# Two-layer latent attention kernel: GpSimd splits cut in pieces, h in PSUM, scalar operands for single columns, second-half loads between weight chunks

## What was changed

GpSimd's (and in one place VectorE's) lo subtractions are issued as several smaller instructions with one increment at the end. The feed-forward's h is written back over the up product in PSUM. Products of single columns take the second column as a scalar operand. The Sinkhorn inverse of the first turn lies in a PSUM bank. VectorE takes 3 Sinkhorn steps before it waits for h_hi, and 12 (formerly 16) after h_lo, up to chunk 7. The second half's features and query weights, formerly issued in one go ahead of the weight chunks 3 to 10, are issued between them, one after every chunk or so.

```diff
+HALF_OPS = NORMS
-STEP_FIRST = {EARLY + i: i * STEP_OPS * STEPS for i in range(3)}
+STEP_FIRST = {EARLY + i: i * HALF_OPS for i in range(3)}
...
 def split_chunk(nc, pool, keep, b, c):
-    nc.gpsimd.tensor_tensor(keep["c_lo"][:, slot, :, 0:n], keep["raw"][:, :, 0:n],
-                            keep["c_hi"][:, slot, :, 0:n].bitcast(F32), ALU.subtract).then_inc(keep["chunk_ready"], 1)
+    for k in range(NK):
+        last = nc.gpsimd.tensor_tensor(keep["c_lo"][:, slot, k, 0:n], keep["raw"][:, k, 0:n],
+                                       keep["c_hi"][:, slot, k, 0:n].bitcast(F32), ALU.subtract)
+    last.then_inc(keep["chunk_ready"], 1)
...
-        self.marginal, self.inverse = (keep[k][:, part, :] for k in ("marginal", "inverse"))
+        self.marginal, self.inverse = keep["marginal"][:, part, :], inverse
...
-        sk = Sinkhorn(keep, 0, 0, EARLY)
+        sk = Sinkhorn(keep, 0, 0, EARLY, ps[0:T, M0 + 1, 0:4 * EARLY].rearrange("p (b n) -> p b n", n=4))
...
-                        nc.vector.tensor_tensor(to[:, :], a[:, :], c[:, :], ALU.mult).then_inc(hyper, 1)
+                        nc.vector.tensor_scalar(to[:, :], a[:, :], c[:, :], None, ALU.mult).then_inc(hyper, 1)
...
-SIDE_EARLY, SIDE_MORE, SIDE_FEED = 12, (1, 7, 8, 11), 16
+SIDE_EARLY, SIDE_MORE, SIDE_FEED = 12, (1, 7, 8, 11), 12
+SIDE_BETWEEN = 3
...
+        self.sk = Sinkhorn(keep, 1, EARLY, B, keep["inverse"][:, :, :])
...
     def split_features(self, engine, ops, b, c):
-        ops.tensor_tensor(self.c_lo[:, c, :, 0:n], self.feats[:, self.slot(b), :, f0:f0 + n],
-                          self.c_hi[:, c, :, 0:n].bitcast(F32), ALU.subtract).then_inc(self.c_ready, 1)
+        for k in range(NK):
+            for i in (slice(0, n // 2), slice(n // 2, n)):
+                last = ops.tensor_tensor(self.c_lo[:, c, k, i], self.feats[:, self.slot(b), k, f0 + i.start:f0 + i.stop],
+                                         self.c_hi[:, c, k, i].bitcast(F32), ALU.subtract)
+        last.then_inc(self.c_ready, 1)
...
     # newton_steps and softmax_bias: tensor_tensor -> tensor_scalar for one column
...
     # split_weights: the 128x1024 subtraction in four, the 128x512 one in two
+        for part in [(j, slice(i, i + 2)) for j in range(2) for i in range(0, NK, 2)]:
...
+        for at in range(CHUNK_IN, CHUNK_ALL, D // 2):
...
     def scalar_feed_forward(self, act, half):
-            nc.scalar.activation(self.h_hi[0:n, i % H_RING, :], self.h[0:n, i % 2, :], ACT.Copy).then_inc(self.h_hi_ready, 1)
+            nc.scalar.activation(self.h_hi[0:n, i % H_RING, :], self.inside(i, n), ACT.Copy).then_inc(self.h_hi_ready, 1)
...
+    def inside(self, i, n):
+        return self.ps[0:n, self.G0 + 2 * (i % 2) + 1, 0:HALF]
...
     def vector_feed_forward(self, dve, half):
-            nc.vector.tensor_tensor(self.h[0:n, i % 2, :], ps[0:n, self.G0 + 2 * (i % 2) + 1, 0:HALF], self.h[0:n, i % 2, :],
-                                    ALU.mult).then_inc(self.h_ready, 1)
+            nc.vector.tensor_tensor(self.inside(i, n), self.inside(i, n), self.h[0:n, i % 2, :], ALU.mult).then_inc(self.h_ready, 1)
+            if half == 0:
+                self.beside(dve, SIDE_BETWEEN)
             dve.wait_ge(self.h_hi_ready, i + 1)
-            nc.vector.tensor_tensor(self.h_lo[0:n, i % H_RING, :], self.h[0:n, i % 2, :], self.h_hi[0:n, i % H_RING, :].bitcast(F32),
+            nc.vector.tensor_tensor(self.h_lo[0:n, i % H_RING, :], self.inside(i, n), self.h_hi[0:n, i % H_RING, :].bitcast(F32),
                                     ALU.subtract).then_inc(self.h_lo_ready, 1)
             if half == 0:
                 self.chunk = f
-                self.beside(dve, SIDE_FEED)
+                self.beside(dve, SIDE_FEED if f < MIX_CHUNKS[0] else 4 * NORMS)
...
     def gate_up(self, pe, half, f):
-            pe.wait_ge(self.h_ready, i - 1)
+            pe.wait_ge(self.h_lo_ready, i - 1)
...
 def feed_half(t, half):
         def _(sp):
             if half == 0:
-                for c in range(NSB):
-                    t.load_features(sp, HB, c)
-                sp.dma_start(t.wq1_hi[:, :, :].bitcast(F32), io["wq1_hi"]).then_inc(t.wq1_in, 16)
                 sp.wait_ge(t.y_done, Y_OPS * HB)
-                sp.dma_start(t.yn[:, :, :].bitcast(F32), io["wq1_lo"]).then_inc(t.wq1_in, 16)
-                ...
-            t.sync_feed_forward(sp, half)
+            for f in range(RAW_RING, NFC):
+                t.reload_weights(sp, NFC * half + f)
+                if half == 0 and f % 2 == 0 and f // 2 - 2 < NSB:
+                    t.load_features(sp, HB, f // 2 - 2)
+                if half == 0 and f == 3:
+                    sp.dma_start(t.wq1_hi[:, :, :].bitcast(F32), io["wq1_hi"]).then_inc(t.wq1_in, 16)
+                if half == 0 and f == 5:
+                    sp.dma_start(t.yn[:, :, :].bitcast(F32), io["wq1_lo"]).then_inc(t.wq1_in, 16)
+                if half == 0 and f in (7, 9):
+                    ...
+                    sp.dma_start(t.wk1_lo[i].bitcast(F32), io["wk1_lo"][:, part, :]).then_inc(t.wk1_in, 16)
```

More of the change, by code:

```diff
@@ L112 @@
 STEP_OPS = 2
-STEP_FIRST = {EARLY + i: i * STEP_OPS * STEPS for i in range(3)}
-assert 3 * NORMS <= 3 * STEP_OPS * STEPS
+HALF_OPS = NORMS
+STEP_FIRST = {EARLY + i: i * HALF_OPS for i in range(3)}
+assert HALF_OPS % 3 == 0 and HALF_OPS <= STEP_OPS * (STEPS - 1)
 MIX_GROUPS, MIX_STEP = (0, 11, 22), 4
@@ L156, with __init__ @@
 class Sinkhorn:
-    def __init__(self, keep, turn, first, last):
+    def __init__(self, keep, turn, first, last, inverse):
         part, n = slice(first, last), last - first
@@ L942, in newton @@
                     dve.wait_ge(hyper, HYPER_OPS * b + (op + 3))
-                    nc.vector.tensor_tensor(result[:, :], root[:, :], newton_t[:, :], ALU.mult).then_inc(hyper, 1)
+                    nc.vector.tensor_scalar(result[:, :], root[:, :], newton_t[:, :], None, ALU.mult).then_inc(hyper, 1)
                     dve.wait_ge(hyper, HYPER_OPS * b + (op + 4))
@@ L1023, in norm_op @@
                 def norm_op(b, s, i):
-                    op = STEP_FIRST[b] + STEP_OPS * s + i if isinstance(b, int) and b in STEP_FIRST else 3 * NORMS
-                    if op < 3 * NORMS:
+                    if isinstance(b, int) and b in STEP_FIRST and STEP_OPS * s + i < HALF_OPS:
+                        op = STEP_FIRST[b] + STEP_OPS * s + i
                         sk.norm_part(nc, dve, op // 3, op % 3, op // 3)
@@ L1378, in __init__ @@
         self.y_copied, self.y_turned, self.out_ready, self.stored = (sem(n) for n in ("yT", "y_turned", "out_ready", "out"))
-        self.sk = Sinkhorn(keep, 1, EARLY, B)
+        self.sk = Sinkhorn(keep, 1, EARLY, B, keep["inverse"][:, :, :])
         self.side = self.side_ops()
@@ L1474, in softmax_bias @@
         dve.wait_ge(self.top_ready, b + 1)
-        nc.vector.tensor_tensor(top[:, :], top[:, :], qbk, ALU.add).then_inc(self.shifted, 1)
+        nc.vector.tensor_scalar(top[:, :], top[:, :], qbk, None, ALU.add).then_inc(self.shifted, 1)
         beside(dve, 1)
         dve.wait_ge(self.shifted, 2 * b + 1)
-        nc.vector.tensor_tensor(top[:, :], qbk, top[:, :], ALU.subtract).then_inc(self.shifted, 1)
+        nc.vector.tensor_scalar(top[:, :], top[:, :], -1.0, qbk, ALU.mult, ALU.add).then_inc(self.shifted, 1)
         beside(dve, 1)
@@ L1623, in newton_steps, with times @@
     def newton_steps(self, dve, part):
[L1624 to L1628, removed]
+        nc, newton, root, var = self.nc, self.newton[:, part], self.root[:, part], self.var[:, part]
+        def times(to, a, c):
+            if part.stop - part.start == 1:
+                self.link(dve, nc.vector.tensor_scalar(to, a, c, None, ALU.mult))
+            else:
+                self.link(dve, nc.vector.tensor_tensor(to, a, c, ALU.mult))
+        times(newton, root, root)
+        times(newton, newton, var)
+        self.link(dve, nc.vector.tensor_scalar(newton, newton, -0.5, 1.5, ALU.mult, ALU.add))
+        times(self.rstd[:, part], root, newton)
     def var_count(self, b):
@@ L1813, in split_weights, with reload_weights @@
         pool.wait_ge(self.w_hi_ready, 2 * n + 1)
-        self.nc.gpsimd.tensor_tensor(self.inner(lo)[:, :, :, 0:rows], self.inner(raw)[:, :, :, 0:rows],
-                                     self.inner(hi)[:, :, :, 0:rows].bitcast(F32), ALU.subtract).then_inc(self.w_ready, 1)
+        for part in [(j, slice(i, i + 2)) for j in range(2) for i in range(0, NK, 2)]:
+            last = self.nc.gpsimd.tensor_tensor(self.inner(lo)[:, part[0], part[1], 0:rows], self.inner(raw)[:, part[0], part[1], 0:rows],
+                                                self.inner(hi)[:, part[0], part[1], 0:rows].bitcast(F32), ALU.subtract)
+        last.then_inc(self.w_ready, 1)
         pool.wait_ge(self.w_hi_ready, 2 * n + 2)
[L1817 to L1824, removed]
+        for at in range(CHUNK_IN, CHUNK_ALL, D // 2):
+            last = self.nc.gpsimd.tensor_tensor(lo[0:rows, at:at + D // 2], raw[0:rows, at:at + D // 2],
```

(18 more changed lines are left out.)

## What the kernel has to compute

```python
x = x + tanh(g_xattn[0]) * gqa_attention(layernorm(x), ctx)   # 16 heads, 4 kv heads, head size 96, keys = context + latents
x = x + tanh(g_ffn[0]) * hyper(layernorm(x))                  # 4 streams of 128, mixed by a 4x4 Sinkhorn matrix per row
x = x + tanh(g_xattn[1]) * feature_attention(layernorm(x), ctx)
x = x + tanh(g_ffn[1]) * swiglu(layernorm(x))                 # hidden size 1376

def hyper(x):
    H_res = sinkhorn(x_norm @ W_res.T + base)     # 50 iterations: divide by row sums, by column sums, ...
    x_mixed = einsum('btij,btjc->btic', H_res, streams)
    return x_mixed + H_post * ((streams . H_pre) @ W_branch)

def feature_attention(text, features):            # keys and values from the features
    Q = text @ Wq.T + bq;  K = features @ Wk.T + bk
    return softmax(Q @ K.T / sqrt(512)) @ features

def swiglu(x):
    h = silu(x @ W_gate.T) * (x @ W_up.T)
    return h @ W_down.T
```

## The kernel as it stood

| | before |
|---|---|
| median time | 1791.29 us |
| profiled execution: its own time, span | 1795.09 us, 1793.3 us |
| TensorE busy | 1588.2 us, 89% |
| VectorE busy | 1242.9 us, 69% |
| ScalarE busy | 871.7 us, 49% |
| GpSimd busy | 416.6 us, 23%, 239 instructions |
| mean granted TensorE clock | 0.95 |

### Profiler output for the unedited kernel

The page is one execution under the profiler, slowest core; times in us unless marked ns, Lnnn a source line. Parts: engine busy times, 40 slices in busy tenths (PEclk is TensorE's granted clock), DMA queues, the critical chain, the costliest instruction groups (busy, mean ns, idle before and its releaser), DMA issues. The chain is left out here.

```text
span 1793.3 us, 26473 instructions
## 1 busy us (share of the span) xinstructions
PE 1588.2 (89%) x9112; PEld 1406.8 (78%) x9112; DVE 1242.9 (69%) x2749; ACT 871.7 (49%) x1785; POOL 416.6 (23%) x239
## 2 busy tenths in 40 slices
PE   4979999999999999899999999989488687589888
PEld 3969889889889889779879878867366476567688
DVE  6357678668668668978988887876589858426621
ACT  3224743844754663663573573474354424436532
POOL 2231111101101101102101104650165236144342
PEclk9989999999999999999999999999788889689989
DMA  6735111022022012011111112312722171114141
GB/s 204 173 99 158 40 43 51 21 58 55 16 63 55 16 51 67 15 48 49 34 40 55 52 29 59 95 57 110 230 88 67 54 241 31 42 67 133 54 124 32
DMA packets 120739, 133.34 MB, mean 74 GB/s; under 512 B 40562, under 2 KB 97010, under 8 KB 119298
## 3 DMA queue, kind: packets, MB, share of 16 engines
q1 hardware_dynamic: 120466, 131.68, 25.3%
q10 hardware_dynamic: 144, 0.00, 0.0%
HBM read 107.64 MB, written 26.00 MB: 75 GB/s over the span
## 5 line engine op out<-in xcount | busy, mean ns | idle before, releaser
L1007 DVE TENSOR_TENSOR a_p_lo<-a_p,a_p_hi 128x400 fp32r<-128x400 f32 (+1 forms) x416 | 269.8, 654 | 122.2 <-ACT a_p_hi L823 119.1
L149 POOL TENSOR_TENSOR keep_c_lo<-keep_raw,keep_c_hi 128x1024 fp32r<-128x1024 f32 (+1 forms) x48 | 117.5, 2449 | 856.8 <-ACT keep_c_hi L808 562.9
L892 DVE TENSOR_REDUCE a_max<-a_ps 100x2 f32<-100x512 f32 (+1 forms) x448 | 258.5, 613 | 28.4 <-PE a_ps L1135 23.3
L818 ACT ACTIVATE a_p<-a_ps 128x400 f32<-128x400 f32 (+1 forms) x416 | 206.1, 495 | 88.4 <-DVE a_p_lo L1007 49.6
L823 ACT ACTIVATE a_p_hi<-a_p 128x400 fp32r<-128x400 f32 (+1 forms) x416 | 223.9, 538 | 26.6 <-PE a_ps L32 1.3
L772 ACT ACTIVATE a_k_hi<-a_ps 96x256 fp32r<-96x256 f32 (+3 forms) x288 | 109.4, 380 | 163.7 <-PE a_ps L32 160.2
L30 PE MATMUL a_ps<-keep_c_hi,keep_wkv 128*128 128x256 f32 (+1 forms) x576 | 167.7, 291 | 11.0 <-PEq L306 11.0
L1135 PE MATMUL a_ps<-a_k_hi,a_q_hi 96*100 96x256 f32 (+1 forms) x768 | 167.8, 288 | 9.8 <-DVE a_max L892 6.5
L30 PE MATMUL a_ps<-a_p_hi,a_v_hi 128*97 128x400 f32 (+1 forms) x416 | 148.7, 358 | 23.1 <-DVE a_p_lo L1007 21.7
L883 DVE TENSOR_TENSOR a_k_lo<-a_ps,a_k_hi 96x256 fp32r<-96x256 f32 (+3 forms) x288 | 121.6, 422 | 66.4 <-ACT a_k_hi L772 60.5
L31 PE MATMUL a_ps<-keep_c_lo,keep_wkv 128*128 128x256 f32 (+1 forms) x576 | 163.2, 283 | 0.0
(11 more groups left out here) (290 smaller groups left out, 3723.9 us busy)
## 6 DMA issues: line engine op xcount, KB each, us to landing
keep_raw<-in_ctxT SPq DMA_DIRECT2D x40, 512.0 KB, 4.1
t_feats<-in_ctxT SPq DMA_DIRECT2D x16, 1024.0 KB, 5.5
t_feats<-in_ctxT SPq DMA_DIRECT2D x8, 840.0 KB, 7.3
t_feats<-in_wgT SPq DMA_DIRECT2D x20, 256.0 KB, 3.4
t_feats<-in_wuT SPq DMA_DIRECT2D x20, 256.0 KB, 4.0
t_feats<-in_wdT SPq DMA_DIRECT2D x20, 256.0 KB, 4.1
a_scale<-recip_scratch SPq DMA_DIRECT2D x32, 150.0 KB, 2.6
q_hi_scratch<-q_q_hi SPq DMA_DIRECT2D x24, 150.0 KB, 3.1
```

The source lines that it names most:

```text
L149: nc.gpsimd.tensor_tensor(keep["c_lo"][:, slot, :, 0:n], keep["raw"][:, :, 0:n], keep["c_hi"][:, slot, :, 0:n].bitcast(F32), ALU.subtract) ...
L818: nc.scalar.activation(p[0:n, g % 2, :], ps[0:n, S0 + g % 3, 0:G * T], ACT.Exp, scale=scale).then_inc(exp_done, 1)
L892: nc.vector.tensor_reduce(maxima[:, heads[0]:heads[-1] + 1, c], ps[0:T, S0 + n % 3, 0:len(heads) * CHUNKS[c][1]].rearrange("p (h k) -> p h ...
L1007: nc.vector.tensor_tensor(p_lo[0:n, s % RING, :], p[0:n, s % 2, :], p_hi[0:n, s % RING, :].bitcast(F32), ALU.subtract).then_inc(p_lo_ready, 1)
```

## A guess before measuring

TensorE, busiest at 89%, was taken as the bound, so its idle time for other engines counted. Terms: 20 + 10 + 9 - 4 = 35 us off, giving 1756 us, with 1732 to 1780 in 8 cases of 10.

## Measured

The kernel now needs 3.2% less time.

The kernel after takes 1736.42 us in the median (four runs, 1734.31 to 1737.56 us), the kernel before 1793.03 us beside it. The ratio is 0.968, 95% interval 0.9653 to 0.9708: faster by 57 us. The profiled execution took 1735.57 us, its span 1733.8 us.

The account below looks back on a forecast made before the run.

Parts of the forecast that it names:

- Feed-forward 0, 20 us off: First half's feed-forward: loads between chunks and three Sinkhorn steps inside the h_hi wait cut TensorE's 32.4 us h_lo waits; 20 us off.
- The longest wait of that stage, 10.8 us at the last chunk, laid to mixing on GpSimd: Feed-forward's last chunk: TensorE's longest h_lo wait, 10.8 us, comes from mixing on GpSimd, which stays but starts earlier.
- The wait for p_lo (the rest of the softmax weights) in the context attention, 10 us off: Context attention: TensorE's 21.7 us for p_lo is partly GpSimd blocking VectorE's two-operand SBUF work; 10 us off.
- The second attention, 9 us off for pT_lo: Second attention: TensorE's 15.2 us for pT_lo is partly GpSimd blocking VectorE's two-operand SBUF work; 9 us off.
- 4 us given back for longer splits: GpSimd's splits: each further piece costs about 0.26 us, eight pieces 1.8 us more per feature split; 4 us lost.
- The case for a slower kernel, splits stretched from 4.6 to over 8 us by VectorE's turns: 24 splits: pieces wait for VectorE, scores wait 3 us each; about 1830 us; chance of slower by over 0.5%: 0.06.
- PSUM operands and scalar forms: VectorE beside GpSimd's splits: inverse or h in PSUM and scalar forms let VectorE in sooner; no size apart from pieces.

## Afterwards

### Why the prediction was right in direction and short in size

The main cause is the cutting of GpSimd's subtractions: with it alone the kernel ran at 0.976 of the time before, about 42 us faster, and with all of the change but it at 0.988, about 22 us faster; the whole change gives 0.968. A forecast of 35 us off (1756 us) stood against 57 measured (1736.42 us), inside the range of 1732 to 1780.

The forecast counted what TensorE stands idle. In the profiled executions that fell by 36.4 us, from 205.1 (1793.3 - 1588.2) to 168.7 (1733.8 - 1565.1), close to the 35. But TensorE's busy time for the same 9112 products fell too, by 23.1 us (1588.2 to 1565.1), and for this the sum had no term. That the idle time came so near is in part luck: it fell by 15.5 us in feed-forward 0 where 20 were counted, by 12.4 up to the end of the context attention where 10 were, and by 8.5 in the two halves of the second attention where 9 less 4 were.

**Feed-forward 0, 20 us off: held, a little short.** The stage shrank by 17.9 us, and TensorE's wait in it for VectorE's rest of h (h_lo, t_n_lo in the trace) from 32.1 to 16.7. With the loads in the old order alone it took 115.7 us in place of 106.1, with ScalarE waiting 12.3 us for the weights of chunk 3; pieces alone gave 4.7 us of it (124.0 to 119.3), and the Sinkhorn steps taken inside the wait for h_hi most likely some 3.

**The longest wait of that stage, 10.8 us at the last chunk, laid to mixing on GpSimd: wrong.** It stayed, at 10.3 us, but GpSimd's mixing was over at 1469.16 us, 17 us before the gate of the last chunk. ScalarE's timeline in the kernel after shows who held it:

```profile
1474.70 1.27 ACT L1760 ACTIVATE t_term<-t_xn,t_res 100x128 f32<-100x128 f32 x4
1475.88 1.27 ACT L1760 ACTIVATE t_p<-t_xn,t_res 100x128 f32<-100x128 f32 x4
1477.05 2.44 ACT L1760 ACTIVATE t_norm_rows<-t_xn,t_res 100x128 f32<-100x128 f32 x8
1479.50 1.28 ACT L1659 ACT_TABLE_LOAD   x1
1483.51 0.20 ACT L1659 ACTIVATE t_root<-t_var 100x4 f32<-100x4 f32 x1 [2.73 <-DVE t_var L1734]
1483.74 1.28 ACT L1661 ACT_TABLE_LOAD   x1
...
1485.25 1.28 ACT L1854 ACT_TABLE_LOAD   x1
1486.55 0.50 ACT L1854 ACTIVATE t_p<-t_ps 96x400 f32<-96x400 f32 x1
```

Sixteen scaled copies (ScalarE's own share of the mixing), three table loads of 1.28 us and a wait of 2.73 us for the variance from VectorE stand ahead of the last gate.

**The wait for p_lo (the rest of the softmax weights) in the context attention, 10 us off: held.** It fell from 21.7 to 11.1 us. The stage as a whole fell by 17.5 us, of which 1.4 lie ahead of its first p_lo (175.1 us before, 173.7 after). 5.1 us are TensorE's busy time for the same products (1185.0, then 1179.9); the mean granted clock reads 0.98 in both, so the cause of that part isn't shown.

**The second attention, 9 us off for pT_lo: the step that failed, as a term left at nothing.** The wait for pT_lo (the rest of the turned softmax weights) did fall by 9.5 us, from 15.2 to 5.7. But the two attention stages shrank by 18.7 and 5.9 us. In attention 0 TensorE's idle time fell by 8.3 us (43.1, then 34.8), and its busy time for the same products by 10.3 us (111.4, then 101.1), as the mean granted clock rose from 0.82 to 0.89. In attention 1 the idle time stayed (17.9 and 17.7 us), and the busy time fell from 101.6 to 95.9 us at a clock of 0.96 in place of 0.90. The sum counted waits and left out what the clock costs behind each of them: 10.3 + 5.7 = 16 us, most of the 22 us by which it was short.

The idle time of attention 1 stayed because another wait grew: for the normalized rows at its end TensorE waited 7.5 us in place of 4.9. Before, GpSimd had finished its splits by then; in the kernel after they still run, and VectorE's product for these rows takes 2.99 us beside them (shown at the end).

**4 us given back for longer splits: the right direction, but the wait that grew doesn't show their price.** TensorE's wait for c_lo, which these splits make, rose from 7.1 to 14.2 us, 11.3 of it in one wait that ends at 1292.57 us. GpSimd's timeline there, two feature splits of eight pieces each:

```profile
1287.03 11.02 POOL L1418 TENSOR_TENSOR t_c_lo<-t_feats,t_c_hi 128x256 fp32r<-128x256 f32 x16 [15.69 <-DMA t_yn<-yn_scratch]
```

The first 5.8 us of that wait lie ahead of the split, while GpSimd stands idle (by the profile for a load), and only the other 5.5 are the split. TensorE's wait for n_lo just ahead is 3.5 us shorter than before (3.8 in place of 7.3), so TensorE came to this point sooner. The case for a slower kernel, splits stretched from 4.6 to over 8 us by VectorE's turns, didn't come: 23 feature splits kept GpSimd busy for 122.9 us in place of 98.7, 5.3 us each in place of 4.3, or 0.15 us for each further piece where 0.26 were counted.

**PSUM operands and scalar forms, counted with the pieces: without an effect beside them.** With all of them undone and the pieces kept, the ratio was 0.9681 (0.9658 to 0.9704). The Sinkhorn inverse does what was said of it: with it in PSUM the Sinkhorn product beside the context attention never took over 223 ns, where it took up to 2340 ns before and up to 755 with pieces and the inverse in SBUF. But behind pieces of 0.7 us little of the delays that such forms spare reaches TensorE: with the forms undone it waited 12.3 us for p_lo and 6.8 for pT_lo, against 11.1 and 5.7.

### What to carry to other kernels

Where a VectorE instruction with two SBUF operands lasts exactly until a GpSimd instruction ends, look up how long that one is before moving work: cutting it in two already gave most of the gain here (0.971 against 0.968 for up to eight pieces and 0.988 whole). When a wait of TensorE is priced, add the products behind it at the lower clock, which cost as much again as the waiting itself in attention 0 (10.3 us beside 8.3). And bulk loads that nobody needs soon belong behind the small ones that an in-order engine is about to wait for: that alone was 9 us.

### What the runs showed of the hardware that was not expected

A VectorE instruction isn't always let in at the first boundary between GpSimd's pieces. With pieces but with single-column products in the tensor form, one such product at the end of attention 1 lasted 3.67 us. VectorE's and GpSimd's timelines there, in the kernel with the operands put back:

```profile
1650.69 3.67 DVE L1632 TENSOR_TENSOR t_newton<-t_root 100x1 f32<-100x1 f32 x1 [0.57 <-ACT t_root L1654]
```

```profile
1650.22 2.75 POOL L1822 TENSOR_TENSOR t_c_lo<-t_feats,t_c_hi 128x256 fp32r<-128x256 f32 x4
1652.94 1.39 POOL L1827 TENSOR_TENSOR t_c_lo<-t_feats,t_c_hi 128x256 fp32r<-128x256 f32 x2
```

It waited while six pieces that stood back to back ran, to the end of the last at 1654.33. In the kernel after the products of single columns with a scalar operand took at most 217 ns in 24 cases, also while such pieces ran (1389.71 to 1393.82). But there the delay moved on to the next instruction, a product of 512 columns that has the scalar form in both kernels. VectorE's and GpSimd's timelines at the end of attention 1 in the kernel after:

```profile
1644.37 2.99 DVE L1627 TENSOR_SCALAR t_norm_rows<-keep_x_rows,t_mv,t_rstd 100x512 f32<-100x512 f32 x1
```

```profile
1642.96 2.76 POOL L1829 TENSOR_TENSOR t_c_lo<-t_feats,t_c_hi 128x256 fp32r<-128x256 f32 x4
1645.68 1.40 POOL L1834 TENSOR_TENSOR t_c_lo<-t_feats,t_c_hi 128x256 fp32r<-128x256 f32 x2
```

It ends at 1647.36, 0.28 us after the last piece; at this place in the kernel before, with GpSimd idle, it took 0.55 us. So pieces bound the delay in most cases, not in all. An operand in PSUM (the Sinkhorn product, 99 cases) and the scalar form of a single column stayed free of it; the scalar form of 512 columns did not.
